# Tiles of 256 rows in the feed-forward's second phase, and another order of GpSimd's and VectorE's work in layer B

**Profile.** How to read it: one execution, slowest core, us unless ns; L and a number is a source line. 1 busy time by engine, 2 the same in 40 slices (tenths; PEclk the granted TensorE clock), 3 DMA queues, 4 the chain that set the end, 5 groups by cost and what they waited for, 6 DMA issues and landing times. The chain is left out here.

```text
span 2599.2 us, 50065 instructions
## 1 busy us (share of the span) xinstructions
PE 2250.4 (87%) x18830; PEld 1789.0 (69%) x18830; DVE 1465.8 (56%) x3290; ACT 1031.3 (40%) x1868; POOL 696.7 (27%) x784
## 2 busy tenths in 40 slices
PE   7799999999999999698689955888888968886997
PEld 6688788878888787577479942455454536765997
DVE  2565554736465463588556634555555517884664
ACT  4333333333333333334244421554454534432553
POOL 3111010101011100356512324333333104661332
PEclk9899999999999999789889976999999989997999
DMA  6400000000000000411634445444444325112453
GB/s 211 129 10 10 10 10 10 18 2 18 10 10 10 10 1 2 128 64 51 235 114 120 125 110 100 83 77 73 70 74 70 56 75 188 49 50 85 117 142 57
DMA packets 152634, 180.67 MB, mean 70 GB/s; under 512 B 48904, under 2 KB 138784, under 8 KB 149152
## 3 DMA queue, kind: packets, MB, share of 16 engines
q1 hardware_dynamic: 138300, 158.81, 22.7%
q0 software_dynamic: 13440, 17.90, 4.1%
q10 hardware_dynamic: 672, 0.79, 0.2%
HBM read 108.70 MB, written 68.75 MB: 68 GB/s over the span
## 5 line engine op out<-in xcount | busy, mean ns | idle before, releaser
L2251 DVE TENSOR_REDUCE b_neg_max<-bank 128x1 f32<-128x512 f32 (+2 forms) x384 | 179.0, 507 | 186.1 <-PE bank L2479 183.6
L2371 ACT ACTIVATE b_probsT<-bank 128x512 f32<-128x512 f32 x320 | 185.7, 604 | 209.0 <-PE bank L2479 196.8
L2010 PE MATMUL bank<-e_hT_hi,k_rwkv 128*128 128x512 f32 x576 | 206.9, 401 | 2.9 <-DVE e_hT_lo L1914 2.9
L1935 DVE TENSOR_TENSOR e_square<-e_relu 128x512 f32<-128x512 f32 x144 | 99.8, 693 | 148.7 <-ACT e_relu L1974 145.9
L1974 ACT ACTIVATE e_relu<-bank,k_bias 128x512 f32<-128x512 f32 x144 | 99.1, 688 | 199.4 <-PE bank L2010 199.1
L786 POOL TENSOR_TENSOR probs<-probs,rcp 128x512 f32<-128x512 f32 x64 | 66.8, 1043 | 386.3 <-DVE rcp L663 386.3
L2023 PE MATMUL bank<-v_rwkv_hi,e_hidden_lo 128*128 (+1 forms) x576 | 162.4, 282 | 0.0
L2023 PE MATMUL bank<-v_rwkv_lo,e_hidden_hi 128*128 (+1 forms) x576 | 162.2, 282 | 0.0
L2023 PE MATMUL bank<-v_rwkv_hi,e_hidden_hi 128*128 (+1 forms) x576 | 161.7, 281 | 0.0
L2479 PE MATMUL bank<-b_k_stacked,b_q_stacked 96*128 96x512 bf16 (+3 forms) x512 | 128.1, 312 | 0.0
L2010 PEld LDWEIGHTS bank<-e_hT_hi,k_rwkv 128*128 128x128 f32 x576 | 110.0, 191 | 22.3 <-DVE e_hT_lo L1914 3.7
(11 more groups left out here) (356 smaller groups left out, 6303.1 us busy)
## 6 DMA issues: line engine op xcount, KB each, us to landing
k_rwkv<-scratch_k SPq DMA_DIRECT2D x16, 2048.0 KB, 14.0
scratch_b_parts<-b_part SPq DMA_DIRECT2D x96, 128.0 KB, 1.8
b_q_stacked<-scratch_b_parts SPq DMA_DIRECT2D x96, 128.0 KB, 4.5
b_k_stacked<-scratch_b_parts SPq DMA_DIRECT2D x96, 128.0 KB, 4.7
scratch_rows<-f_hq SPq DMA_DIRECT2D x18, 516.0 KB
e_rows<-scratch_rows SPq DMA_DIRECT2D x18, 516.0 KB
x_tokens<-in_x_dram SPq DMA_DIRECT2D x8, 512.0 KB, 8.6
scratch_x_out<-x_tokens SPq DMA_DIRECT2D x8, 512.0 KB
```

The lines of the kernel that those rows point to most:

```text
L1935: nc.vector.tensor_tensor(sq[:, q % 2], r[:, q % 2], r[:, q % 2], ALU.mult).then_inc(s["square_done"], 1)
L2010: last = nc.tensor.matmul(data[:], ff.k_part(i % 2, a)[:, k, c * P:(c + 1) * P], hT[b][:, i % 2, k], start=n == 0, stop=n == len(steps) - 1)
L2251: last = nc.vector.tensor_reduce(neg_max[:, half % 2, t, head + e:head + e + 1], data[:, at:at + (t + 1) * P], AX_X, ALU.max, negate=True)
L2371: nc.scalar.activation(probsT[:, ring, u], fl.data("st", pair, u)[:], ACT.Exp, scale=DB ** -0.5).then_inc(fl.released("st", pair, u), 1)
```

**Old kernel.**

| what | before |
|---|---|
| median of 3 runs (lowest, highest) | 2598.07 us (2596.22, 2604.06) |
| profiled execution, time and span | 2600.99 us, 2599.2 us |
| granted clock, mean of the span | 0.937 |
| PE, DVE, ACT, POOL busy | 87%, 56%, 40%, 27% |
| stretch 2400 to 2500 us (second phase, second run): PE busy, granted clock, DMA share, GB/s | 100%, 1.00, 0.53, 147 |
| stretch 1500 to 1600 us (start of layer B): PE busy, granted clock, DMA share | 48%, 0.71, 0.53 |

**Reference program.**

```python
# attention B
q, k = rotary(h @ Wq.T), rotary(h @ Wk.T)
out = softmax(causal(q @ k.T * scale)) @ v @ Wo.T
# feed-forward, for each token
winners = argmax(conf * shares * difficulty + affinity)     # one of three experts
hr = square(relu(h @ K_rwkv[e]))                            # 256 -> 1024, e = 0, 1
out_rwkv = hr @ V_rwkv[e]                                   # 1024 -> 256
out_trans = (h @ W1 * sigmoid(state @ W2)) @ W3             # third expert
x = x + out_of_the_winner * (win_conf / (win_conf + 1e-6))
```

**Change tried.** The tiles of the second phase have 256 rows, 17 of them (4352 rows). Two chunks of hidden features share a unit of work, so that ScalarE's copies and VectorE's operations keep 512 columns per partition, while a matmul of the first product has 256 columns instead of 512. Both channel blocks of a transposed tile lie in one bank, the transposes of the next tile come after the first of four units (before: after the third of eight), and the output of a tile takes one bank. In layer B, the first keys (batch 0, first half) are rotated and split by VectorE; their stores and those of the first queries have a semaphore of their own. GpSimd splits maxima at the start of a slot instead of its end. The core of the diff:

```diff
-TILES = B + 1
-POSITIONS = TILES * T
+RT = 2
+ROWS = RT * P
+TILES = B * T // ROWS + 1
+POSITIONS = TILES * ROWS
+CLEARS = -(-POSITIONS // T)
+QT = HT // 2
...
-    N = TILES * HT
-    order = [(("hT", 0, k), 6 + k) for k in range(CT)] + [(("h", q), q % 2) for q in range(AHEAD)]
+    N = TILES * QT
+    order = [(("hT", 0), 6)] + [(("h", q), q % 2) for q in range(AHEAD)]
...
         if c == 0:
-            order += [(("e", i, b), 2 + 2 * (i % 2) + b) for b in range(2)]
-        if c == 2 and i + 1 < TILES:
-            order += [(("hT", i + 1, k), 6 + k) for k in range(CT)]
+            order += [(("e", i), 2 + i % 2)]
+        if c == 0 and i + 1 < TILES:
+            order += [(("hT", i + 1), 6 + (i + 1) % 2)]
...
             def load_k(i):
                 which = sp.value_load(ff.flags[0:1, sequence[i]:sequence[i] + 1], min_val=0, max_val=1)
-                sp.wait_ge(*read("h", (i - 1) * HT - 1))
+                sp.wait_ge(*read("h", (i - 1) * QT - 1))
...
-                if c == 1 and i:
+                if c == 0 and i:
                     deliver(i - 1)
-                if c == 4 and i + 1 < TILES:
+                if c == 1 and i + 1 < TILES:
                     turned_lo(i + 1)
-                if c == 5 and i + 2 < TILES:
+                if c == 2 and i + 2 < TILES:
                     take(i + 2)
...
-                nc.scalar.activation(r[:, q % 2], fl.data("h", q)[:], ACT.Relu, bias=ff.k_bias[i % 2][:, c:c + 1]).then_inc(
-                    fl.released("h", q), 1)
...
+                for n in range(2):
+                    nc.scalar.activation(r[:, q % 2, n], fl.data("h", q)[:, n * ROWS:(n + 1) * ROWS], ACT.Relu,
+                                         bias=ff.k_bias[i % 2][:, 2 * c + n:2 * c + n + 1]).then_inc(s["relu_done"], 1)
...
-                if q % HT == 4 and q // HT + 1 < TILES:
-                    turned_hi(q // HT + 1)
+                if q % QT == 1 and q // QT + 1 < TILES:
+                    turned_hi(q // QT + 1)
...
-                for n, (k, a, b) in enumerate(steps):
-                    last = nc.tensor.matmul(data[:], ff.k_part(i % 2, a)[:, k, c * P:(c + 1) * P], hT[b][:, i % 2, k], start=n == 0,
-                                            stop=n == len(steps) - 1)
+                for half in range(2):
+                    for n, (k, a, b) in enumerate(steps):
+                        at = (2 * c + half) * P
+                        last = nc.tensor.matmul(data[:, half * ROWS:(half + 1) * ROWS], ff.k_part(i % 2, a)[:, k, at:at + P], hT[b][:, i % 2, k], start=n == 0,
+                                                stop=n == len(steps) - 1)
...
-                if c == 2 and i + 1 < TILES:
+                if c == 0 and i + 1 < TILES:
                     turn(i + 1)
...
+FIRST_KEYS = (0, 1)
...
-                spread(0, 0)
-                spread(0, 1)
+                sp.wait_ge(s["lo_done"], 1)
+                for c in range(3):
+                    sp.dma_start(parts_out[0, c], parts[c][:, 0]).then_inc(s["first_stored"], 16)
+                sp.wait_ge(s["keys_split"], 1)
+                for c in range(3):
+                    sp.dma_start(parts_out[1, c], parts[c][:, 1]).then_inc(s["first_stored"], 16)
+                sp.wait_ge(s["first_stored"], 96)
+                for side in range(2):
+                    for row, c in enumerate((Q_PARTS, K_PARTS_B)[side]):
+                        sp.dma_start(stacked[side][0][row * DB:(row + 1) * DB, :, :],
+                                     parts_out[side, c].rearrange("(h d) t -> d h t", d=DB)).then_inc(stack_loaded[0], 16)
...
+                def first_keys():
+
+                    v_ = nc.vector
+                    ready(read("qk", *FIRST_KEYS))
+                    v_.tensor_tensor(swapped[:, 1], swapped[:, 1], sin[:], ALU.mult).then_inc(s["keys_turned"], 1)
+                    ready((s["keys_turned"], 1))
+                    v_.tensor_tensor(rotated[:, 1], rotated[:, 1], swapped[:, 1], ALU.add).then_inc(s["keys_rotated"], 1)
+                    ready((s["hi_done"], 2))
+                    v_.tensor_tensor(rotated[:, 1], rotated[:, 1], parts[0][:, 1], ALU.subtract).then_inc(s["keys_rest"], 1)
+                    ready((s["mid_done"], 2))
+                    v_.tensor_tensor(parts[2][:, 1], rotated[:, 1], parts[1][:, 1], ALU.subtract).then_inc(s["keys_split"], 1)
...
                 for slot in range(FIRST_SLOT, SLOTS):
                     if slot == FRONT["qk"][1] + 1:
+                        first_keys()
                         fill_ones()
...
                 for slot in range(FIRST_SLOT, SLOTS):
+                    for n, f in steps_at(slot + 1, FRONT["max"]):
+                        split_max(n, f)
                     if batch_at(slot, FRONT["stats"]) is not None:
                         deviation(batch_at(slot, FRONT["stats"]))
                     for n, step in steps_at(slot - 1, FRONT["qk"]):
-                        split_rest(n, step)
+                        if (n, step) != FIRST_KEYS:
+                            split_rest(n, step)
...
-                        rotate(n, step)
-                    for n, f in steps_at(slot + 1, FRONT["max"]):
-                        split_max(n, f)
+                        if (n, step) != FIRST_KEYS:
+                            rotate(n, step)
```

More of the change, by code:

```diff
@@ L1302, in _ @@
             sp.wait_ge(s["empty_done"], 2)
-            for i in range(TILES):
-                sp.dma_start(moe.rows[i * T:(i + 1) * T, :].rearrange("(t p) c -> p t c", p=P), empty).then_inc(rows_cleared, 16)
+            for i in range(CLEARS):
+                tiles = min(TT, (POSITIONS - i * T) // P)
+                sp.dma_start(moe.rows[i * T:i * T + tiles * P, :].rearrange("(t p) c -> p t c", p=P), empty[:, 0:tiles]).then_inc(rows_cleared, 16)
             if prepares:
@@ L1518, in _ @@
                     if j == 1:
-                        ready((rows_cleared, TILES * 16))
+                        ready((rows_cleared, CLEARS * 16))
                     if j >= 2:
@@ L1848, in experts @@
     sem = lambda name: core.signals.sem(f"{name}_{run}")
[L1849 to L1852, removed]
+    rows, hT = buf("e_rows", [P, 2, RT, ROW]), split("e_hT", [P, 2, CT, ROWS])
+    r, sq, h2 = buf("e_relu", [P, 2, 2, ROWS]), buf("e_square", [P, 2, 2, ROWS]), split("e_hidden", [P, SQ_RING, 2, ROWS])
+    y, token, scale = buf("e_y", [P, 2, RT, C]), buf("e_token", [P, 3, RT], mybir.dt.uint32), buf("e_scale", [P, 3, RT])
+    names = ("hT_hi", "taken", "relu_done", "square_hi", "square_done", "hidden_done", "y_done")
     s = {n: sem("e_" + n) for n in names}
@@ L1855, in experts @@
     k_loaded = [sem(f"k_loaded{p}") for p in range(2)]
-    added = lambda p, tiles: (moe.added[p], (run * ((TILES + 1 - p) // 2) + tiles) * TT * 16)
+    of_parity = lambda p: (TILES + 1 - p) // 2
+    added = lambda p, tiles: (moe.added[p], (run * of_parity(p) + tiles) * RT * 16)
+    flat = lambda ap: ap.rearrange("p c n -> p (c n)")
     sequence = [0, TILES - 1, *range(1, TILES - 1)]
-    N = TILES * HT
-    order = [(("hT", 0, k), 6 + k) for k in range(CT)] + [(("h", q), q % 2) for q in range(AHEAD)]
+    N = TILES * QT
+    order = [(("hT", 0), 6)] + [(("h", q), q % 2) for q in range(AHEAD)]
     for q in range(N):
-        i, c = q // HT, q % HT
+        i, c = divmod(q, QT)
         if q + AHEAD < N:
@@ L1877, in load_rows @@
                 if i >= 2:
-                    sp.wait_ge(*full("hT", i - 2, CT - 1))
+                    sp.wait_ge(*full("hT", i - 2))
                     sp.wait_ge(s["taken"], (i - 1) * 2)
-                at = sequence[i] * T
-                sp.dma_start(rows[:, i % 2], moe.rows[at:at + T, :].rearrange("(t p) c -> p t c", p=P)).then_inc(rows_loaded[i % 2], 16)
+                at = sequence[i] * ROWS
+                sp.dma_start(rows[:, i % 2], moe.rows[at:at + ROWS, :].rearrange("(t p) c -> p t c", p=P)).then_inc(rows_loaded[i % 2], 16)
             def load_k(i):
                 which = sp.value_load(ff.flags[0:1, sequence[i]:sequence[i] + 1], min_val=0, max_val=1)
-                sp.wait_ge(*read("h", (i - 1) * HT - 1))
+                sp.wait_ge(*read("h", (i - 1) * QT - 1))
                 sp.dma_start(ff.kbuf[i % 2][:].bitcast(F32), moe.k[bass.ds(which, 1)].rearrange("e p n -> (e p) n")).then_inc(k_loaded[i % 2], 16)
@@ L1894, in _ @@
             for p in range(2):
-                sp.wait_ge(rows_loaded[p], 16 * ((TILES + 1 - p) // 2))
-                sp.wait_ge(k_loaded[p], 32 * ((TILES - 1 - p) // 2))
+                sp.wait_ge(rows_loaded[p], 16 * of_parity(p))
+                sp.wait_ge(k_loaded[p], 32 * (of_parity(p) - 1))
         @block.vector
@@ L1911, in turned_lo @@
             def turned_lo(i):
[L1912 to L1915, removed]
+                ready((s["hT_hi"], i + 1))
+                nc.vector.tensor_tensor(flat(hT[1][:, i % 2]), fl.data("hT", i)[:], flat(hT[0][:, i % 2]).bitcast(F32), ALU.subtract).then_inc(
```

(98 more changed lines are left out.)

**Effect.** New time over old: 0.9691, so faster.

The changed kernel takes 2520.94 us (median of 4 runs, 2504.20 to 2525.91) against 2600.28 us for the kernel before (4 runs, 2596.22 to 2604.06): a ratio of 0.9691, with a 95% interval from 0.9655 to 0.9726.

The account below looks back on a forecast made before the run. It took TensorE as never resting in the second phases. From 2598 us it took 19 (tiles), 7 (tail) and 5 (keys and maxima), and added 5 for stalls: 2572 us. It predicted 2573 us, between 2556 and 2599.

Parts of the forecast that it names:

- The tiles: Second phase: 17 tiles of 256 rows at 11.8 us take 201 us instead of about 210, 9.5 us less a run.
- the first keys: Layer B's start: keys on VectorE return a fifth of the 23.7 us first wait, about 5 us together with maxima first.
- the mechanism of the second phases: Feed-forward's second phase: TensorE never rests, so 4352 rows instead of 4608 save time, 19 us for both.
- The maxima: Layer B: TensorE waits 7.4 us for GpSimd's maxima; splitting them first returns about 5 us together with the keys.
- the narrow matmul: Second phase's first product: twelve matmuls of 256 columns take 1.42 us, about 2% more than six of 512.
- The tail: Each run's end: two output additions left behind the last product instead of four, 3.7 us twice, 7 us in all.
- The weights' fetch: Second phase: the expert's 2 MB, fetched per 11.8 us instead of 23.4, fit, as 8 + 12 goes into 23.6 us.
- The rival: Second phase: weights' fetch takes 16 us, each tile 13.8 us, all tiles 231 us, kernel near 2626 us; slower has 0.11.
- The stalls: Second phase: VectorE's taking of the next rows waits for earlier additions; 5 us allowed as a cost.

**Why the prediction was right in direction and wrong in size.**

The forecast was 2573 us, 25 us less than the 2598 us it set out from; the kernel became 79 us faster. The direction and the mechanism of the second phases held. The step that failed is what GpSimd's order costs in layer B, and this order is the main cause of the outcome: changed alone, it brought 41 us. A smaller step, the first keys, failed as well.

- **The maxima: the step that failed.** GpSimd splits the row maxima of layer B's scores, and TensorE needs the parts for the second score product. The forecast took 7.4 us for TensorE's wait for them and gave about 5 us for maxima and first keys together, worked out as a fifth of the keys' wait; the maxima had no price of their own in the sum. The 7.4 us were read from a stretch that ended at 1700 us, while layer B's scores run from 1579.5 to 2110.1 us. Over all of it TensorE waited 40.2 us in 14 pieces. With the splitting of the maxima moved from the end of a slot (one turn of layer B's loop) to its start, and nothing else changed, the kernel went from 2599.41 to 2558.45 us, 41 us less (22 to 46 us by the interval). In the trace the wait is gone and the scores' stretch is 35.1 us shorter, against 40.7 us in the whole change. The Trainium skill, "Perfetto Trace Analysis", section "Optimization Strategy", says to look for the gaps of the engine that matters within the timestamps of the regime of interest. This case bears it out: the 120.5 of the regime's 530.6 us that the forecast's rows cover held 7.4 of its 40.2 us of this wait.
- **Why the order mattered.** The maxima need 1.4 us on GpSimd, but stood behind two rotation steps of 1.27 and 1.26 us for queries or keys that were wanted only later. With the maxima moved ahead of the rotation only, one such wait fell from 3.85 to 1.29 us, the sum of waits from 40.2 to 8.0 us, and the kernel took 2575.11 us.
- **Not all of the wait is gain.** In the whole change TensorE's idle time in that stretch fell by 28.1 us, as 8.9 us of waits for later stacked keys and 3.4 us for rows of maxima appeared.
- **The waits cost clock too.** TensorE's busy time in that stretch fell by 12.6 us for the same 3307 matmuls, at a mean granted clock of 0.97 instead of 0.94; with the maxima moved alone it fell by 10.2 us, at 0.96. The busy times of the kernel before and of the two with only the keys or only the tiles changed lie within 5.6 us of each other. The forecast had no term for this.
- **The tiles: right, a little small.** The forecast gave 9.5 us a run for 4352 rows instead of 4608; the traces show 11.8 and 11.9. The term that was mis-sized is the narrow matmul: it was taken as 2% dearer (1.42 us for twelve, the price in the second product), and took 1.36 us in the first. With the tiles alone the kernel took 2564.93 us, 34.5 us less.
- **The tail: nearly right.** The forecast gave 3.7 us a run for two additions to the output fewer behind the last product; the stretches behind the two phases became 3.0 and 3.2 us shorter.
- **The weights' fetch: right.** It was held to fit, and it does: it lands in 7.3 us (median), the queue still waits 9.6 us for each free buffer, and TensorE is busy in 180 of 180 us. The rival, a fetch of 16 us with tiles of 13.8 us, did not come: a tile took 11.60 us. Its run of 231 us is also short of 17 x 13.8 = 234.6 us.
- **The stalls: not needed.** The 5 us allowed for VectorE's taking of the next rows were not seen; TensorE had no gap in 185 us of the first run's second phase and 180 us of the second's.
- **The first keys: wrong.** A fifth of TensorE's wait for the first stacked keys (23.7 us) was to return. The wait is 24.2 us after the change, and with only the first keys moved to VectorE the kernel took 2599.44 against 2599.41 us. Keys were ready earlier, but their six transfers then ran together with the queries' six, and took 8.2 us instead of 4.6 us to land.

**What to carry to other kernels.**

A wait must be summed over the whole stage in which it recurs; a stretch cut for another purpose shows its kind but not its size. On an engine that is mostly idle, the order of its work still decides when a busy engine goes on: put the short step that others wait for ahead of long steps that are wanted later. Making data ready earlier brings nothing where it then joins a burst of transfers that lands at the same time.

**What the runs showed of the hardware.**

A matmul of 256 columns in the first product cost 1.36 / 12 = 0.113 us, about half of the 1.40 / 6 = 0.233 us for 512 columns, with new weights for each matmul in both forms and a granted clock of 1.00.

TensorE's granted clock (1.00 is 2.4 GHz, 0.50 is 1.2 GHz) went with its waits in layer B. In the kernel before, the 10 us that held a wait of 3.85 us for GpSimd's maxima stood at a mean of 1.00 and the next 10 us at 0.83. From 120.5 us behind the first score product to the last, the mean was 0.97 in that kernel and 0.96 with only the first keys moved or only the tiles changed. It was 0.98 with the maxima moved ahead of the rotation, 0.99 with only the maxima moved to a slot's start, and 1.00 in the whole change.

VectorE's operation on two operands in SBUF, the on-chip memory, slowed down beside GpSimd's. With the first keys on VectorE, the timeline has:

```profile
1550.88 1.26 POOL L2347 TENSOR_TENSOR b_rotated<-b_rotated,b_swapped 128x512 f32<-128x512 f32 x1
...
1551.44 1.26 DVE L2260 TENSOR_TENSOR b_swapped<-b_swapped,sin 128x512 f32<-128x512 f32 x1
...
1552.73 0.69 DVE L2262 TENSOR_TENSOR b_rotated<-b_rotated,b_swapped 128x512 f32<-128x512 f32 x1
```

The operation of VectorE that began while GpSimd was at work took 1.26 us, ending 0.56 us after GpSimd's; the next one, begun with GpSimd idle, took 0.69 us. The Trainium skill, "SBUF — State Buffer", section "SBUF: two separate sides", describes the port pair that the two engines share as an exclusive lock which the first holds for its whole instruction. These rows agree to 0.13 us: a VectorE operation that began only when GpSimd's ended would have ended 0.69 us after it, and this one did after 0.56 us.
